# A selective-scan layer on 8 cores: Silu and softplus as single activations, wider exponentials, transposed sums, quantisation on VectorE

### Which function is being tuned?

```python
xn = layernorm(x)
xc = silu(causal_conv(xn, conv_w, taps=4) + conv_b)
delta = softplus(xc @ Wd.T + bd)
Bm, Cm = xc @ Wb.T, xc @ Wc.T                       # (b, l, 16)
h[t] = exp(-exp(log_a) * delta[t]) * h[t-1] + delta[t] * xc[t] * Bm[t]
y[t] = sum over the 16 states of h[t] * Cm[t]
ssm = (y * sigmoid(xn @ Wg.T + bg)) @ Wo.T + bo
scale = max(abs(kernel)) / 7
w = clip(round(kernel / scale), -8, 7) * scale
out = x + ssm + xn @ w + bias + (xn @ a) @ b
```

### Which lines change?

Silu and softplus become one ScalarE activation each, with their own function; the VectorE steps that built them go. The exponentials of the prefix and of the main tokens, two instructions of 512 columns for each half and state, become one of 1024. The sums over the states on TensorE use the transposing form with the product as the operand that is turned (`is_transpose=True`). GpSimd keeps four operations of the quantisation and VectorE does the other seven, ahead of the prefix sums in the head. The input of state 0 is made by tokens and turned like that of the other states. The gate goes straight from PSUM through Tanh on ScalarE, its projection moves between the first states, three in four states (instead of every second) give one of their four input tiles to ScalarE, and the filling products on TensorE (`keep_busy`) behind the first ones are left out.

```diff
+    ACT_UB = [n for n in range(1, STATE) if n % 4]
+    EXPS = 5
+    LEAD = 3
...
+            pool.wait_ge(scales_ready, 1)
+            nc.gpsimd.tensor_scalar(q_hi[:], kern[:], s_inv, SPLIT, ALU.mult, ALU.add).then_inc(q_link, 1)
+            links[0] += 1
+            pool.wait_ge(q_link, links[0])
+            nc.gpsimd.tensor_scalar(q_hi[:], q_hi[:], 1.0, -SPLIT, ALU.mult, ALU.add).then_inc(high_ready, 1)
+            nc.gpsimd.tensor_scalar(q_val[:], kern[:], s_inv, 0.0, ALU.mult, ALU.add).then_inc(value_ready, 1)
+            pool.wait_ge(value_ready, 1)
+            pool.wait_ge(high_ready, 1)
+            nc.gpsimd.tensor_tensor(q_lo[:], q_val[:], q_hi[:], ALU.subtract).then_inc(low_ready, 1)
...
-            for step in range(10):
-                quantise(step)
             for h in range(HALVES):
                 pool.wait_ge(prefix_delta_ready, h + 1)
-                nc.gpsimd.tensor_tensor(u[:, PREFIX, h], u[:, PREFIX, h], xc[:, PREFIX, h],
+                nc.gpsimd.tensor_tensor(u[:, PREFIX, h], prefix_delta[:, h], xc[:, PREFIX, h],
                                         ALU.mult).then_inc(u_ready[PREFIX], 1)
+            for h in range(HALVES):
                 pool.wait_ge(u_ready[PREFIX], h + 1)
                 times_u(0, slice(h, h + 1))
-            quantise(10)
-            times_u(1)
-            for n in range(1, STATE):
+            times_b(1)
+            for h in range(HALVES):
+                times_u(1, slice(h, h + 1))
+            for n in range(2, STATE):
                 times_b(n)
-                if n + 1 < STATE:
...
+                times_u(n)
...
+            act.wait_ge(zeros_set, 1)
+            nc.scalar.activation(table_loaded[:], steps[:, 0, PREFIX, 0:1], ACT.Silu)
...
+            def silu(c, h):
                 if h == 0:
                     act.wait_ge(conv_done, c + 1)
-                    nc.scalar.activation(half_conv[:, c, 0], conv_ps(c), ACT.Identity, bias=col(CONV_B, 0))
-                    nc.scalar.activation(tanh_ps(c, 0), conv_ps(c), ACT.Tanh, bias=col(CONV_B, 0)
-                                         ).then_inc(tanh_ready[h], 1)
+                    nc.scalar.activation(xc[:, c, 0], conv_ps(c), ACT.Silu, bias=col(CONV_B, 0)).then_inc(xc_ready, 1)
                 else:
                     act.wait_ge(conv_done_dve, c + 1)
-                    nc.scalar.activation(tanh_ps(c, 1), half_conv[:, c, 1], ACT.Tanh).then_inc(tanh_ready[h], 1)
...
+                    nc.scalar.activation(xc[:, c, 1], conv_acc[:, c], ACT.Silu).then_inc(xc_ready, 1)
+
+            def softplus(c, h):
+                act.wait_ge(delta_done, HALVES * c + h + 1)
                 if c == PREFIX:
-                    act.wait_ge(folded, h + 1)
-                    nc.scalar.activation(prefix_log(h), prefix_log(h), ACT.Exp, bias=col(BD, h)).then_inc(sp_exp, 1)
+                    nc.scalar.activation(prefix_delta[:, h], delta_ps(c, h), ACT.Softplus, bias=col(BD, h)
+                                         ).then_inc(prefix_delta_ready, 1)
                 else:
-                    act.wait_ge(sp_abs, h + 1)
...
+                    nc.scalar.activation(steps[:, h, MAIN], delta_ps(c, h), ACT.Softplus, bias=col(BD, h)
+                                         ).then_inc(delta_ready, 1)
+
+            def state_exps(n, h):
+
+                if n < LEAD:
+                    act.wait_ge(steps_ready, h + 1)
+                    act.wait_ge(delta_ready, h + 1)
...
+                nc.scalar.activation(exps[:, n % EXPS, h].rearrange("p c t -> p (c t)"),
+                                     steps[:, h].rearrange("p c t -> p (c t)"), ACT.Exp,
+                                     scale=a_col[:, h, n:n + 1]).then_inc(exps_ready, 1)
...
+            def gate(h):
+                act.wait_ge(gate_done, h + 1)
+                act.wait_ge(gate_bias_halved, 1)
+                nc.scalar.activation(gate_t[:, h], gate_ps(h), ACT.Tanh, bias=col(BG, h), scale=0.5
+                                     ).then_inc(gate_ready, 1)
+
+            silu(PREFIX, 0)
+            silu(PREFIX, 1)
             last_taps(MAIN)
-            half_and_tanh(PREFIX, 1)
             act.wait_ge(ab_done, 1)
             nc.scalar.copy(ab_sb[:], ab_ps).then_inc(ab_copied, 1)
             act.wait_ge(pick_loaded, 16)
             nc.scalar.copy(pick[:], pick_rows[:]).then_inc(pick_made, 1)
-            half_and_tanh(MAIN, 1)
-            half_and_tanh(MAIN, 0)
+            silu(MAIN, 1)
             nc.scalar.copy(own_tokens(MAIN, 1), xT_ps(MAIN, 1)).then_inc(own_copied, 1)
-            act.wait_ge(zeros_set, 1)
...
+            silu(MAIN, 0)
+            nc.scalar.activation(table_loaded[:], steps[:, 0, PREFIX, 0:1], ACT.Softplus)
+            for c in (PREFIX, MAIN):
+                for h in range(HALVES):
+                    softplus(c, h)
             act.wait_ge(a_ready, 1)
-            act.wait_ge(zeros_set, 1)
...
+            state_exps(0, 0)
+            state_exps(0, 1)
+            act.wait_ge(u_turned, 1)
+            for j in reversed(range(PAIRS)):
+                nc.scalar.copy(u_tok[:, 2 * j:2 * j + 2].rearrange("p t d -> p (t d)"), u_tok_ps(j)
                                ).then_inc(u_tok_ready, 1)
+            act.wait_ge(u_tok_ready, PAIRS)
+            act.wait_ge(bc_ready, 1)
+            for tt in range(TT // 2):
+                ins = nc.scalar.activation(ub_tok_slot(0)[:, tt], u_tok[:, tt], ACT.Identity,
+                                           scale=bc_tok[:, tt, 0:1])
+            ins.then_inc(ub_first_act, 1)
             times_b_last(1)
-            for h in range(HALVES):
...
+            for n in range(1, LEAD):
+                for h in range(HALVES):
+                    state_exps(n, h)
+                if n + 1 < LEAD:
+                    times_b_last(n + 1)
+            gate(0)
             for n in range(STATE):
                 if n > 0:
                     times_c(n - 1, 0)
                     times_c(n - 1, 1)
-                if n + 2 in ACT_UB:
...
+                if n == 1:
+                    gate(1)
+                if n + LEAD in ACT_UB:
+                    times_b_last(n + LEAD)
+                for h in range(HALVES):
+                    if n + LEAD < STATE:
+                        state_exps(n + LEAD, h)
...
+            def times_b_first():
+                dve.wait_ge(u_tok_ready, 1)
+                dve.wait_ge(bc_ready, 1)
+                for tt in range(TT // 2, TT):
+                    ins = nc.vector.tensor_scalar(ub_tok_slot(0)[:, tt], u_tok_ps(1)[:, (tt - TT // 2) * D:
+                                                                                      (tt - TT // 2 + 1) * D],
+                                                  bc_tok[:, tt, 0:1], None, ALU.mult)
+                ins.then_inc(ub_first_dve, 1)
...
+            def quantise():
+                dve.wait_ge(high_ready, 1)
+                quant_link_to(nc.vector.scalar_tensor_tensor(out=q_res[:], in0=q_hi[:], scalar=ns_hi, in1=kern[:],
+                                                             op0=ALU.mult, op1=ALU.add))
+                quant_link_to(nc.vector.scalar_tensor_tensor(out=q_res[:], in0=q_hi[:], scalar=ns_lo, in1=q_res[:],
+                                                             op0=ALU.mult, op1=ALU.add))
+                dve.wait_ge(low_ready, 1)
+                quant_link_to(nc.vector.scalar_tensor_tensor(out=q_res[:], in0=q_lo[:], scalar=s_neg, in1=q_res[:],
+                                                             op0=ALU.mult, op1=ALU.add))
+                quant_link_to(nc.vector.scalar_tensor_tensor(out=q_val[:], in0=q_res[:], scalar=s_inv, in1=q_val[:],
+                                                             op0=ALU.mult, op1=ALU.add))
+                quant_link_to(nc.vector.tensor_scalar(q_val[:], q_val[:], ROUND, -ROUND, ALU.add, ALU.add))
+                quant_link_to(nc.vector.tensor_scalar(q_val[:], q_val[:], -QMAX - 1.0, QMAX, ALU.max, ALU.min))
+                dve.wait_ge(ab_copied, 1)
+                nc.vector.scalar_tensor_tensor(out=Wff[:].rearrange("p h d -> p (h d)"), in0=q_val[:], scalar=s_q,
+                                               in1=ab_sb[:], op0=ALU.mult, op1=ALU.add).then_inc(wff_ready, 1)
...
-            prefix_relu(0)
-            prefix_fold(0)
-            prefix_relu(1)
-            prefix_fold(1)
+            quantise()
             prefix_steps(0)
             prefix_steps(1)
-            relu(0)
-            main_steps(0)
+            main_u(0)
+            main_u(1)
+            dve.wait_ge(b_done, 1)
+            nc.vector.tensor_copy(b_parts[:], b_prefix_ps).then_inc(b_high, 1)
             dve.wait_ge(b_high, 1)
             nc.vector.tensor_tensor(b_rest, b_prefix_ps[0:2 * BROWS], b_parts[0:2 * BROWS],
                                     ALU.subtract).then_inc(b_less_high, 1)
+            dve.wait_ge(b_less_high, 1)
+            nc.vector.tensor_copy(b_parts[0:2 * BROWS], b_rest).then_inc(b_middle, 1)
```

(125 more changed lines are left out.)

287 lines of the change are left out of this document (60 added, 227 removed).

### What did one profiled run look like?

The page is one execution under the profiler, slowest core; times in us unless marked ns, Lnnn a source line. Parts: engine busy times, 40 slices in busy tenths (PEclk is TensorE's granted clock), DMA queues, the critical chain, the costliest instruction groups (busy, mean ns, idle before and its releaser), DMA issues.

```text
span 122.8 us, 2626 instructions; the slowest of 8 cores (119.3 to 122.8 us)
## 1 busy us (share of the span) xinstructions
PE 109.5 (89%) x667; PEld 80.0 (65%) x667; DVE 96.4 (78%) x175; ACT 87.7 (71%) x168; POOL 88.5 (72%) x116
## 2 busy tenths in 40 slices
PE   4993999999994795899988999986999999999991
PEld 1342546444280453789867878875888988897880
DVE  0067809969999999999979689988699999988351
ACT  0040467388999699999998999997889978629000
POOL 2017306799886789999999999899999999910000
PEclk9999599999999999999999999999999999999999
DMA  1897400000000000000000000000000000000005
GB/s 30 225 241 183 153 0 0 3 0 8 3 0 0 0 0 0 0 0 8 0 0 3 5 0 0 0 5 0 0 0 5 5 0 0 0 0 5 0 0 171
DMA packets 3821, 3.23 MB, mean 26 GB/s; under 512 B 976, under 2 KB 3664, under 8 KB 3808
## 3 DMA queue, kind: packets, MB, share of 16 engines
q1 hardware_dynamic: 2656, 2.26, 6.6%
q10 hardware_dynamic: 1152, 0.81, 2.6%
HBM read 2.55 MB, written 0.52 MB: 25 GB/s over the span
## 4 chain that ended last, share of the span: by engine, by line
PE 42%; issue 17%; DVE 16%; POOL 13%; ACT 5%; DMA 4%; DVEq 1%; ACTq 0%; POOLq 0%
PE banks L971 13%; PE banks L925 7%; POOL ub_tok L424 6%; PE banks L957 6%; POOL exps L413 4%; DMA x_tok<-x 4%; PE banks L872 3%; DVE hist L741 3%; PE banks L1046 3%; PE banks L938 3%; PE banks L906 2%; PE banks L980 2%; DVE half_conv L674 2%; PE banks L859 1%; DVE exps L714 1%
## 5 line engine op out<-in xcount | busy, mean ns | idle before, releaser
L413 POOL TENSOR_TENSOR exps<-exps,u 128x1024 f32<-128x1024 f32 (+1 forms) x17 | 38.1, 2243 | 2.3 <-ACT exps L515 1.9
L741 DVE TENSOR_TENSOR_SCAN hist<-main_decays,h,banks 128x512 f32<-128x512 f32 (+1 forms) x32 | 38.1, 1231 | 0.0
L971 PE MATMUL banks<-ident_sb,hc_tok 128*128 128x128 f32 x240 | 30.7, 281 | 0.0
L971 PEld LDWEIGHTS banks<-ident_sb,hc_tok 128*128 128x128 f32 x240 | 28.0, 191 | 3.2 <-issue 3.2
L532 ACT ACTIVATE hc_tok<-banks,bc_tok 128x256 f32<-128x256 f32 x60 | 23.4, 477 | 6.8 <-PE banks L957 6.7
L714 DVE SCALAR_TENSOR_TENSOR exps<-exps,prefix_counts_sb,banks 128x512 f32<-128x512 f32 x32 | 22.6, 744 | 6.3 <-PE banks L906 5.6
L424 POOL TENSOR_SCALAR ub_tok<-u_tok,bc_tok 128x256 f32<-128x256 f32 x52 | 23.9, 474 | 0.3 <-ACT u_tok L581 0.3
L523 ACT ACTIVATE main_decays<-steps,a_col 128x512 f32<-128x512 f32 x32 | 23.0, 731 | 0.0
L515 ACT ACTIVATE exps<-steps,a_col 128x512 f32<-128x512 f32 x32 | 23.0, 726 | 0.0
L925 PE MATMUL banks<-ident_sb,ub_tok 128*128 128x128 f32 x120 | 15.8, 274 | 4.2 <-POOL ub_tok L424 2.4
L925 PEld LDWEIGHTS banks<-ident_sb,ub_tok 128*128 128x128 f32 x120 | 13.2, 141 | 6.2 <-issue 6.0
(11 more groups left out here) (120 smaller groups left out, 132.6 us busy)
## 6 DMA issues: line engine op xcount, KB each, us to landing
x_tok<-x ACTq DMA_DIRECT2D x2, 256.0 KB, 6.4
x_tok<-x SPq DMA_DIRECT2D x2, 256.0 KB, 5.8
WdT<-wd_t SPq DMA_DIRECT2D x1, 256.0 KB, 9.5
kern_sb<-kern ACTq DMA_DIRECT2D x1, 256.0 KB, 9.7
bias_sb<-bias SPq DMA_DIRECT2D x1, 256.0 KB, 7.0
WgT<-wg_t SPq DMA_DIRECT2D x1, 256.0 KB, 7.0
WoT<-wo_t SPq DMA_DIRECT2D x1, 256.0 KB, 6.9
out<-xn_tok SPq DMA_DIRECT2D x1, 256.0 KB, 2.5
```

The costliest lines, as they stand in the source:

```text
L413: nc.gpsimd.tensor_tensor(eu, eu, u[:, PREFIX, halves], ALU.mult).then_inc(eu_ready, halves.stop - halves.start)
L741: nc.vector.tensor_tensor_scan(hist_slot(n)[:, h, tok], decays_slot(n)[:, h, tok], ub_ps(i)[:, tok], start, ALU.mult, ALU.add).then_inc(sc ...
L971: ins = nc.tensor.matmul(y_ps(j)[:, h, t * P:(t + 1) * P], hc_tok[:, n % 2, 2 * j + t, h * P:(h + 1) * P], ident[:], start=(n == 0 and h = ...
```

### How fast was the old version?

| | value |
|---|---|
| median of three runs | 124.89 us |
| time of the profiled execution | 124.7 us |
| span of the profiled execution, slowest core | 122.8 us (cores 119.3 to 122.8) |
| TensorE matmuls | 109.5 us busy, 89% |
| VectorE | 96.4 us, 78% |
| ScalarE | 87.7 us, 71% |
| GpSimd | 88.5 us, 72% |
| chain that ended last | TensorE 42%, issue 17%, VectorE 16%, GpSimd 13%, ScalarE 5%, DMA 4% |

### What was expected?

The prediction split the kernel into head, fifteen state periods and tail, with VectorE setting the loop's pace once TensorE's sums need one pass. 124.9 - 5.2 (loop) - 3 (head) - 1 (tail) = 115.7, say 115.5 us, range 111.5 to 119.5.

### Faster or slower?

Run time went down by 2.7%.

The changed kernel takes 121.44 us (median of four runs, 121.32 to 121.69) beside 124.86 us for the kernel before: ratio 0.9729, 95% interval 0.9701 to 0.9756. The forecast was 115.5 us with a range of 111.5 to 119.5, so the sign was right and about 6 us of the gain are missing.

What follows compares the result with a forecast made beforehand.

Steps and rivals of the forecast that it cites:

- Pace of the loop: Periods from state to state: VectorE sets the pace at 4.0 us instead of 4.35, giving back 5.2 us over fifteen.
- Head: Stretch up to the first start of a state: 3 us gained, from about 5 brought forward and about 2 taken back.
- The first half: In the head, one softplus each should bring the last product of delta forward by about 5 us.
- The 2 us given back: In the head, turning state 0's input and seven VectorE quantisation steps ahead of the prefix sums cost about 2 us.
- The rival: Head without filling products: TensorE at half clock, some 13 us of matmuls double, about 128.5 us; slower by over 2%: 0.04.
- Tail: After the last state's start: half of the last sums goes, 1 us gained.
- The sum: Whole kernel: 124.9 - 5.2 - 3 - 1 = 115.7, say 115.5 us.

### Why the prediction had the sign right and the size wrong

**The main cause of the measured gain is the pace of the later states, and without the transposing sums next to nothing of the gain is left.** The kernel went from 124.86 to 121.44 us. From state 3 to state 15 the mean of the cores fell from 51.1 to 46.7 us. With the sums as plain products and all the rest of the change kept, TensorE was busy without a gap, these twelve periods took 48.6 us (4.05 each), and the kernel took 124.55 us, ratio 0.9944 to the kernel before. With the transposing form the same sums are one pass instead of two (120 matmuls and 17.7 us instead of 240 and 30.7 us), the first step of a state on VectorE waits for nothing from state 3 on, and the ratio is 0.9729. The difference of the two ratios is 2.2%, 2.7 of the 3.4 us gained; in the profiles it lies in the later periods (1.9 us), the first three (0.6) and the tail (0.8).

**The rest of the change cancels itself.** With plain sums it still shortened the later twelve periods by 2.6 us (51.1 to 48.6), but state 0 started 1.5 us later and the first three periods took 1.6 us longer. That the 2.6 us come from the quantisation steps taken off GpSimd fits the kernel before, whose chain runs through some of them, as through this one on its slowest core:

```profile
59.19 1.26 POOL L358 TENSOR_TENSOR q_val<-q_res,q_val 128x512 f32<-128x512 f32 x1
```

On that core the six later periods with such a step (one of them on VectorE) took 4.23 to 5.37 us and the six without one 4.05 us, the pace of the plain sums. It wasn't tried alone.

**Pace of the loop: the mechanism was right, its reach was not.** The forecast took 4.0 us for all fifteen periods, 5.2 us gained, with VectorE as the limit. From state 3 on VectorE is the limit, and at 3.89 us even better, with little room behind it: from 60 to 100 us VectorE is 98% busy, GpSimd 99% and ScalarE 97 to 100%. But the first three periods took 15.1 us, 0.9 us more than before (14.2). So the loop gave 3.5 us (65.3 to 61.8). The stretched periods come mostly from the gate, which the change put between the first states: its projections take TensorE 2.87 and 1.98 us ahead of the turns that VectorE waits for, and the sums wait for its second Tanh. With the gate left out the three periods took 12.4 us and the kernel 118.34 us; what projections and Tanh cost each wasn't separated. The kernel before had the gate there too, all of it ahead of state 1 (3.70 us on TensorE), and a first period of 5.0 to 6.8 us. So the first periods were never steady, and the forecast gave them the steady pace.

**Head: this step failed.** The forecast was 3 us gained: 5 by one softplus, 2 given back by the turning of state 0's input and the quantisation on VectorE. The first half was sound: the last product of delta and input, `u`, was done 3.4 us earlier on the mean of the cores (37.9 to 34.5), and 4.5 us earlier (33.4) with six of VectorE's seven quantisation steps left out. The 2 us given back were the term that was mis-sized: the six steps cost 1.0 us, and from `u` to the first state it took 6.7 instead of 2.2 us, so state 0 started 1.1 us later than before. The path from that product to state 0 was not followed. State 0 by tokens needs B and C by tokens, and the change put their projection behind the turning of `u` on TensorE, which had to wait 3.3 us for `u` first; the granted clock then was at half, and the projection took 3.46 us, where it takes 1.97 us at full speed. With the projection alone moved ahead, `u` to state 0 took 4.1 us and the kernel 118.9 us (ratio 0.9475). With the wait alone filled with products it took 4.5 us and the kernel 119.69 us (ratio 0.9627). So the late projection costs 2.6 us as it stands and only 0.4 us at full clock. The other 1.9 us (2.2 to 4.1) are VectorE's own work, which now stands behind `u`: splitting B into parts, copying B and C and making two tiles of state 0's input, without a wait in between. With the six quantisation steps left out the kernel took 119.88 us (ratio 0.9667).

**The rival was half right.** It had the clock at half through the whole head for want of filling products, 13 us lost and a slower kernel. The clock did fall for that reason, since filling the wait kept it up at least until the projection of B and C was done, but only from 36 to about 49 us on the slowest core, and it cost about 3 us, not 13: with the wait filled, 2.2 us ahead of state 0 and 0.7 us in the first periods came back, 1.75 us of the kernel's time (121.44 to 119.69). The main convolution and the projections for softplus kept full speed (1.00 from 18 to 33 us).

**Tail: right.** From the start of state 15 to the end the slowest core took 14.4 instead of 15.4 us, 1 us as forecast (0.8 us on the mean of the cores, 15.5 to 14.7; with plain sums 15.4).

**The sum.** Forecast 5.2 + 3 + 1 = 9.2 us; measured, on the mean of the cores, 3.5 - 1.1 + 0.8 = 3.2 us, and 3.4 us in the medians. When the projections of B and C and of the gate were put into and right behind TensorE's wait for `u` in the head, with no work left out, the kernel took 117.04 us, so 4.4 us of what was missing was order and idle time. On the mean of the cores the loop then gave 4.9 us and the tail 1.0 us, nearly as forecast, but state 0 started only 1.2 us earlier than before, not 3: VectorE's own work behind `u` stays. Its first three periods took 12.57 us on the one core whose granted clock stayed at full speed, and 13.0 to 14.6 us on the seven where it fell.

### What carries over to other kernels?

A faster head moves the end of one chain, and the next instruction on each in-order engine may stand behind a wait that has nothing to do with it: follow the chain on to the first instruction of the loop, engine by engine, and put work that is ready into the waits. A pace read in steady state holds only from the state on where no one-time work stands between the states, so count the first periods on their own. Where summing products only move data through an identity, look at how many passes they take; here the transposing form halved them and handed the pace to VectorE.

### What did the runs show of the hardware?

TensorE's clock cost more than idle time: on the slowest core 3.3 us of waiting were followed by some 13 us at half clock, in which the turning of `u` took 1.94 instead of 1.06 us and sixteen turns 3.71 us (0.23 us each), where eight later ones took 1.04 us (0.13 us each). In these traces the length of the wait alone doesn't tell whether the clock falls. With B and C moved ahead a wait of 1.44 us left the turning of `u` at 1.06 us on the slowest core, but on another core of the same run 1.07 us of waiting were followed by a turning of 1.94 us, and the kernel before waited 2.50 us and turned `u` in 1.06 us.

VectorE slowed beside GpSimd. The last quantisation step took 1.50 us while GpSimd multiplied the prefix:

```profile
29.53 3.13 POOL L378 TENSOR_TENSOR u<-prefix_delta,xc 128x512 f32<-128x512 f32 x2 [4.70 <-ACT prefix_delta L440]
...
30.05 1.50 DVE L682 SCALAR_TENSOR_TENSOR Wff<-q_val,sc,ab_sb 128x512 f32<-128x512 f32 x1 [0.17 <-DVE q_val L680]
```

The same step took 0.74 us with GpSimd idle, in the kernel without the six steps ahead of it. The two prefix scans took 3.39 us, and 4.45 us when they began together with that product. In the kernel before a scan took 1.22 us although GpSimd multiplied beside it; there one of its inputs lay in PSUM. The Trainium skill, page "SBUF — State Buffer", section "SBUF: two separate sides", states that the two engines share a pair of ports as an exclusive lock, which a VectorE operation with two SBUF inputs takes against a GpSimd operation that reads SBUF. By that rule the quantisation steps were cheap as long as GpSimd had nothing to do, and dear once the prefix product ran beside them; the trace agrees with it (1.50 against 0.74 us, and 1.22 us for a scan with only one input in SBUF).
